# First half columns of each layer fetched at the end of the layer ahead, one scatter per sorted tile, loop counts loaded phase by phase (graph network, Trainium2)

**Profile.** The page is one execution under the profiler, slowest core; times in us unless marked ns, Lnnn a source line. Parts: engine busy times, 40 slices in busy tenths (PEclk is TensorE's granted clock), DMA queues, the critical chain, the costliest instruction groups (busy, mean ns, idle before and its releaser), DMA issues. The chain is left out here.

```text
span 3121.0 us, 48595 instructions
## 1 busy us (share of the span) xinstructions
PE 1653.9 (53%) x14526; PEld 1129.9 (36%) x14526; DVE 2021.5 (65%) x9316; ACT 846.4 (27%) x1810; POOL 1034.8 (33%) x1090
## 2 busy tenths in 40 slices
PE   1599999997999989999777870000000000000000
PEld 1499999993555545555554440000000000000000
DVE  7799999983443401112452232688888898888885
ACT  1377777760000000101011010222232222222331
POOL 6300000000000051000000056777777777777741
PEclk8799999998999999999898895555555555555555
DMA  4145545458888689885854563222222222222210
GB/s 110 57 190 230 211 196 235 200 212 308 275 280 268 197 271 314 272 275 173 326 204 178 187 217 87 54 55 55 55 54 54 55 54 55 54 55 55 52 35 14
DMA packets 227636, 485.92 MB, mean 156 GB/s; under 512 B 25664, under 2 KB 180414, under 8 KB 221062
## 3 DMA queue, kind: packets, MB, share of 16 engines
q1 hardware_dynamic: 188918, 411.27, 37.0%
q0 software_dynamic: 34624, 70.83, 9.9%
q10 hardware_dynamic: 3920, 2.03, 0.2%
HBM read 356.13 MB, written 127.95 MB: 155 GB/s over the span
## 5 line engine op out<-in xcount | busy, mean ns | idle before, releaser
L1325 PE MATMUL bank<-l_slot,parts 128*128 128x512 f16 (+2 forms) x4550 | 906.8, 358 | 42.3 <-DMA l_slot<-adj 24.3
L1677 POOL DMA_INDIRECT g_ring<-table,g_source x764 | 726.0, 950 | 261.9 <-issue 234.7
L1325 PEld LDWEIGHTS bank<-l_slot,parts 128*128 128x128 f16 x4550 | 407.6, 99 | 479.7 <-DMA l_slot<-adj 25.7
L821 ACT ACTIVATE b_batch<-bank 128x1000 f16<-128x1000 f32 (+1 forms) x400 | 393.2, 988 | 171.1 <-PE bank L860 165.7
L874 PE MATMUL bank<-b_batch,parts 128*128 128x128 f16 (+1 forms) x6250 | 401.4, 218 | 2.0 <-issue 2.0
L874 PEld LDWEIGHTS bank<-b_batch,parts 128*128 128x128 f16 x6250 | 372.1, 98 | 14.4 <-issue 2.1
L1739 ACT ACTIVATE parts<-g_ring,g_c 128x128 f32<-128x128 f32 x764 | 227.3, 386 | 411.2 <-DVE g_c L1897 411.2
L1431 DVE SCALAR_TENSOR_TENSOR l_acc<-bank,rcnt,l_acc 128x128 f32<-128x128 f32 x200 | 56.9, 344 | 425.4 <-PE bank L1336 425.4
L1487 POOL CAST place_i<-place 128x25 int32<-128x25 f32 x1 | 0.2, 205 | 979.1 <-POOLq L84 979.1
L1365 ACT ACTIVATE l_sums<-bank,unscales 128x512 f32<-128x512 f32 (+2 forms) x91 | 57.8, 635 | 935.0 <-PE bank L1325 935.0
L1913 DVE SCALAR_TENSOR_TENSOR bank<-bank,g_ab,parts 128x128 f32<-128x128 f32 x876 | 242.6, 351 | 55.0 <-ACT parts L1739 51.2
(11 more groups left out here) (298 smaller groups left out, 2112.7 us busy)
## 6 DMA issues: line engine op xcount, KB each, us to landing
l_slot<-adj SPq DMA_DIRECT2D x60, 1664.0 KB, 7.3
adj<-b_batch SPq DMA_DIRECT2D x49, 2000.0 KB, 9.7
l_slot<-adj SPq DMA_DIRECT2D x60, 1536.0 KB, 6.9
l_slot<-sum_adj SPq DMA_DIRECT2D x18, 1664.0 KB, 9.1
l_slot<-sum_adj SPq DMA_DIRECT2D x18, 1536.0 KB, 9.5
sum_adj<-b_total SPq DMA_DIRECT2D x25, 800.0 KB, 12.5
g_ring<-table,g_source POOLq DMA_INDIRECT x764, 2.6
l_column<-sum_adj SPq DMA_DIRECT2D x6, 1664.0 KB, 13.6
```

What stands on the lines that cost most here:

```text
L821: act.activation(batch[:, e, 0:n, :, at:at + 4], counts.rearrange("p n (h c) -> p h c n", h=n), ACT.Copy).then_inc(evicted, 1)
L1325: one = pe.matmul(bank, now[:, a, part, :], slot[hb % slots][:, 0:n, (a - a0) * WIDE:(a - a0 + 1) * WIDE], start=(k == 0 and a == 0 and pa ...
L1677: pool.indirect_dma_start(l.ring[:, k, t, :], None, table, bass.IndirectOffsetOnAxis(l.source[:, k, t:t + 1], 0)) \
```

**Old kernel.**

| what | value |
|---|---|
| time, median of 3 runs | 3120.44 us (3119.37 to 3120.9) |
| the profiled execution's own time, and its span | 3123.16 us, 3121.0 us |
| PE busy | 1653.9 us (53%) |
| DVE busy | 2021.5 us (65%) |
| ACT busy | 846.4 us (27%) |
| POOL busy | 1034.8 us (33%) |
| later layers, by the start of their matmuls | 728 to 1868 us |
| walk over the edges, by its first gather | from 1899 us |
| chain that ended last | POOL 23%, issue 9%, DVE 6% |

**Task.**

```python
def _rgcn_conv(h, src, dst, edge_types, W, root, bias):      # three layers
    seg = dst * R + edge_types
    sums = segment_sum(h[src], seg, N_NODES * R).reshape(N_NODES, R, -1)
    mean = sums / maximum(cnt, 1.0)
    return einsum('nrd,rde->ne', mean, W) + h @ root + bias
# one layer over the edges in both directions
out = h @ W_self.T + b_self + (segment_sum(h[src_all], dst_all) @ W_neig.T + b_neig)
# two layers of this form
def _sage_conv(x, src, dst, W_l, b_l, W_r, num_nodes):
    mean = segment_sum(x[src], dst) / maximum(deg, 1.0)[:, None]
    return mean @ W_l + b_l + x @ W_r
# last block: the edges of a node are taken one after the other
messages = mobius_add(x[src], -x[dst])
def body(out, em):
    m, idx = em
    return (out.at[idx].set(mobius_add(out[idx], m)), None)
total, _ = lax.scan(body, out0, (messages, dst))
return mobius_add(x, mobius_scalar_mul(1.0 / maximum(count, 1.0), total))
```

**Change tried.** Two tiles `ahead` (one for each of the first two half columns of a layer) live through the whole kernel; the tiles of other stages are laid over them. At the end of the stage ahead the sync queue fetches the next layer's first two half columns into them. The slots take the half columns from the third on. The keys that one layer broadcasts to all partitions are asked for after the fourth half column, not ahead of the first. Rows and features are put side by side in `table_sb` (a ScalarE copy for each group of tiles) and go out by one scatter per tile. `walk` loads a phase's loop counts when it comes to that phase.

```diff
+def fetch_ahead(sync, m, layer):
+    stream, by_tile = layer["stream"], layer["rels"] == 1
+    for k, (a0, a1) in enumerate(HALVES):
+        if layer.get("both_ways", False):
+            to = m["ahead"][k].rearrange("p (t c) -> p t c", t=HW)[:, 0:a1 - a0, :]
+            of = stream.rearrange("(t p) c -> p t c", p=P)[:, a0:a1, 0:4 * P]
+        else:
+            cols, wide = (4, P) if by_tile else (GB, NB)
+            to = m["ahead"][k].rearrange("p (b c) -> p b c", b=cols)[:, :, 0:(a1 - a0) * wide]
+            of = stream.rearrange("(b p) c -> p b c", p=P)[:, 0:cols, a0 * wide:a1 * wide]
+        sync.dma_start(to, of).then_inc(m["ahead_in"][k], 16)
...
@@ adjacency_and_first_layer, sync @@
+                    if isinstance(t, int) and t == T:
+                        sync.wait_ge(used, units_before(T))
+                        for parity in range(2):
+                            sync.wait_ge(store[parity], 2 * 32)
+                        fetch_ahead(sync, m, m["first_layer"])
...
@@ conv_layer, sync @@
-                if rank:
-                    sync.dma_start(key_all[:, :], ...).then_inc(keys_in, 16)
...
+                            if is_ahead(i, hb):
+                                continue
                             if is_past(here - slots + 1):
                                 wait_apart(sync, half_done, here - slots + 1)
...
+                            if rank and isinstance(here, int) and here == 3:
+                                sync.dma_start(key_all[:, :], ...).then_inc(keys_in, 16)
                 bodies(sync, body)
+                if following is not None:
+                    if both_ways:
+                        sync.wait_ge(column_turned, GROUPS * len(pairs))
+                    else:
+                        sync.wait_ge(half_done, 2)
+                    fetch_ahead(sync, m, following)
...
@@ conv_layer, scalar @@
+                    if root is None:
+                        act.activation(m["table_sb"][:, tiles_of(g, k), RW:TW], x_sb[:, tiles_of(g, k), :], ACT.Copy) \
+                            .then_inc(x_kept, 1)
...
@@ conv_layer, gpsimd @@
-                        pool.dma_start(table[:, t0:t1, :], m["table_sb"][:, t0:t1, :]).then_inc(tabled, 16)
+                        pool.dma_start(table[:, t0:t1, :], m["table_sb"][:, t0:t1, 0:RW]).then_inc(tabled, 16)
+                        pool.wait_ge(x_kept, g + 1)
                         for t in range(t0, t1):
                             pool.indirect_dma_start(m["sorted_rows"], sorted_at(t), m["table_sb"][:, t, :], None).then_inc(tabled, 16)
-                        for t in range(t0, t1):
-                            pool.indirect_dma_start(m["sorted_x"], sorted_at(t), x_sb[:, t, :], None).then_inc(tabled, 16)
-                    pool.wait_ge(tabled, 16 * (GROUPS + 2 * T))
+                    pool.wait_ge(tabled, 16 * (GROUPS + T))
...
@@ gyro_sum, walk @@
-            bodies = [eng.value_load(trips[0:1, g:g + 1], min_val=0, max_val=BLOCK) for g in range(NP)]
-            begins = [0] + [eng.value_load(trips[0:1, NP + g:NP + g + 1], min_val=0, max_val=BLOCK) for g in range(NP - 1)]
-            more = eng.value_load(trips[0:1, 2 * NP - 1:2 * NP], min_val=0, max_val=E // KB)
-            ended = eng.value_load(trips[0:1, 2 * NP:2 * NP + 1], min_val=0, max_val=2 * BLOCK)
-            doubled = begins[1]
+            load = lambda at, most: eng.value_load(trips[0:1, at:at + 1], min_val=0, max_val=most)
+            bodies, begins, doubled = [], [0], None
             for g in range(NP):
+                bodies.append(load(g, BLOCK))
+                if g:
+                    begins.append(load(NP + g - 1, BLOCK))
+                    doubled = begins[1]
                 with eng.If(bodies[g] > 0):
...
+            more = load(2 * NP - 1, E // KB)
+            ended = load(2 * NP, 2 * BLOCK)
```

More of the change, by code:

```diff
@@ L170, in build @@
         table = dram("table", (T * P, RW), FP)
-        sorted_rows = dram("sorted_rows", (T * P, RW), FP)
-        sorted_x = dram("sorted_x", (T * P, D), FP)
+        sorted_rows = dram("sorted_rows", (T * P, TW), FP)
         key_row = dram("key_row", (T, P), FP)
@@ L208, in build @@
         bias_2 = sb("bias_2", [P, 2, D], FP)
+        ahead = [sb(f"ahead{k}", [P, GB * HW * NB], HF) for k in range(2)]
+        ahead_in = [nc.alloc_semaphore(f"ahead_in{k}") for k in range(2)]
         with ExitStack() as for_adjacency:
@@ L211, in sb_for_adjacency @@
                 return for_adjacency.enter_context(nc.sbuf_tensor(name, shape, dtype))
-            low_t = sb_for_adjacency("low_t", [P, T, NB], HF)
-            code_t = sb_for_adjacency("code_t", [P, T, NB], HF)
+            low_t, code_t = (x[:, OH * P:OH * P + T * NB].rearrange("p (t n) -> p t n", n=NB) for x in ahead)
             rel_v = sb_for_adjacency("rel_v", [P, T, KB], HF)
-            count_to = sb_for_adjacency("count_to", [P, P, RUN], HF)
+            count_to = ahead[1][:, OH * P + T * NB:OH * P + T * NB + P * RUN].rearrange("p (n i) -> p n i", i=RUN)
             prologue(nc, A, locals())
             overflow_edges(nc, locals(), 0, R, False, rcnt, w_rel[:, 0:R])
+            first_layer = dict(stream=adj, rels=R)
             adjacency_and_first_layer(nc, locals())
@@ L236, in build @@
             if n == 5:
-                table_sb = sb("table_sb", [P, T, RW], FP)
+                table_sb = sb("table_sb", [P, T, TW], FP)
                 m["table_sb"] = table_sb
@@ L240, in build @@
             overflow_edges(nc, m, n, layer["rels"], layer.get("both_ways", False), layer["scale"], layer["w"])
-            conv_layer(nc, m, n, **layer)
+            conv_layer(nc, m, n, following=layers[n] if n < len(layers) else None, **layer)
         gyro_sum(nc, A, m)
+        FINISHED.extend(ahead_in)
         nc.clear_and_free_semaphores(list(FINISHED))
@@ L296, in prologue @@
         deviation, rstd, shift = (sb(n, [P, T], FP) for n in ("deviation", "rstd", "shift"))
-        h = sb("h", [P, T, D], FP)
+        h = m["ahead"][0][:, 0:2 * T * D].bitcast(FP).rearrange("p (t d) -> p t d", d=D)
         h_t = m["parts"][1][:, :, :, :].rearrange("p t h d -> p t (h d)").bitcast(FP)
@@ L300, in prologue @@
         most, most_all = sb("most", [P, 1], FP), sb("most_all", [P, 1], FP)
-        sizes, column = sb("sizes", [P, 3 * R + 3 + 2, D], FP), sb("column", [P, 3, D], FP)
+        sizes = m["ahead"][1][:, 0:2 * (3 * R + 3 + 2) * D].bitcast(FP).rearrange("p (n d) -> p n d", d=D)
+        column = sb("column", [P, 3, D], FP)
         bound = sb("bound", [P, 3], FP)
@@ L623, in adjacency_and_first_layer @@
     with stage(nc, "b_") as (sb, sem):
-        hot_low = sb("hot_low_b", [P, 2, OH // RUN, P, RUN], HF)
+        hot_low = [m["ahead"][k][:, 0:OH * P].rearrange("p (g n i) -> p g n i", n=P, i=RUN) for k in range(2)]
         hot_code = sb("hot_code_b", [P, 2, OH // RUN, 2 * C, RUN], HF)
@@ L703, in make_hot @@
                     shape = [rows.stop - rows.start, OH // RUN, n, RUN]
-                    dve.tensor_tensor(to[rows, k], count_to[rows, 0:n, :].unsqueeze(1).broadcast_to(shape),
+                    dve.tensor_tensor(to[k][rows] if to is hot_low else to[rows, k], count_to[rows, 0:n, :].unsqueeze(1).broadcast_to(shape),
                                       codes[rows, bass.ds(t, 1), k * OH:k * OH + OH].rearrange("p o (g i) -> p (o g) i", i=RUN)
@@ L859, in count @@
                         g, i = (v * 4 + n) // RUN, (v * 4 + n) % RUN
-                        last = pe.matmul(banks[:, at:at + 2 * C], hot_low[:, k, g, :, i], hot_code[:, k, g, :, i],
+                        last = pe.matmul(banks[:, at:at + 2 * C], hot_low[k][:, g, :, i], hot_code[:, k, g, :, i],
                                          start=True, stop=True)
@@ L1106, in conv_layer @@
 def conv_layer(nc, m, number, rels, stream, scale, w, root, bias, norm=False, rank=False, put_in_order=False,
-               both_ways=False):
+               both_ways=False, following=None):
     psum, ident, ident_h, base, x_sb = m["psum"], m["ident"], m["ident_h"], m["base"], m["x_sb"]
@@ L1134, in conv_layer @@
         if both_ways:
-            column = [sb(f"column{i}", [P, HW, 4 * P], HF) for i in range(COLUMNS)]
+            column = [x.rearrange("p (t c) -> p t c", t=HW) for x in m["ahead"]]
+            column += [sb(f"column{i}", [P, HW, 4 * P], HF) for i in range(2, COLUMNS)]
             column_in = [sem(f"column_in{i}") for i in range(COLUMNS)]
@@ L1155, in conv_layer @@
             squares = sb("squares", [P, T, D], HF)
-            pad_cleared, squared, tabled = sem("pad_cleared"), sem("squared"), sem("tabled")
+            pad_cleared, squared, x_kept, tabled = sem("pad_cleared"), sem("squared"), sem("x_kept"), sem("tabled")
             most, most_all = sb("most", [P, len(STOPS)], FP), sb("most_all", [P, len(STOPS)], FP)
@@ L1165, in conv_layer, with is_ahead, slot_at, wait_for_slot @@
             h_done_of = lambda g: (acc_read, g + 1)
+        def is_ahead(i, hb):
```

(52 more changed lines are left out.)

**Estimate beforehand.** Bounds where the change acts: TensorE's idle wait for each later layer's first half column, and GpSimd's tail with the loads behind it. Gains of 38 + 9 + 2 = 49 us take 3120 to 3071 us, range 3057 to 3090.

**After the run.** Change in run time: -1.7%.

The changed kernel takes 3065.99 us (median of 6 runs, 3063.08 to 3067.57) against 3120.57 us before (6 runs, 3119.14 to 3121.92): 54.6 us less, a ratio of 0.9825, 95% interval 0.9814 to 0.9836.

A forecast was written before the change was run, and what follows sets the result against it.

The forecast's parts named there:

- the overlap in the layer over both directions: Start of that layer: some 4 us more gained, as its slots no longer queue behind its first two columns.
- the layers' term: Starts of the five later layers: TensorE's idle time falls by 34 us, plus 4 us over both directions: 38 us.
- What stays of a layer's start: Start of each of five later layers: about 3.3 us of barrier stay, 17 us of the 51 us idle.
- GpSimd's tail: End of the last layer: seven feature scatters behind the last squares go, 9 us gained.
- Late loop counts: Start of the walk: twelve register loads move to later phases; 8 us saved, nearly all given back, 2 us gained.
- The rival: Walk's gathers: late counts make each address 0.06 us dearer, 53 us over 876 gathers, 3125 us; slower given 0.05.
- Third to fifth half column: Layer starts: still fetched behind the barrier, but hidden by two halves of matmuls, 11 to 12 us; no new wait.

**Why the prediction was right, and where its steps were off.**

The prediction was 3071 us, the kernel takes 3066.0: 54.6 us gained where 49 were forecast. Direction and place were right, and so was the mechanism of four of the five layers and of the loop counts. Two terms were off in size, and the overlap in the layer over both directions was taken wrongly. One by one, the parts of the change account for 30.7 us (early fetch, undone), 14.6 (single scatter, undone), 2.3 (late loop counts, undone) and 6.3 (order of the keys, made alone in the kernel before): 53.9 of the 54.6 us. That the layers' term came so near its forecast is in part luck, as said below.

- **Main cause, TensorE no longer waits for a layer's first half column.** With the first two half columns of each layer asked for behind the layer's barrier again, in the same tiles and the same order, the kernel took 3096.7 us, 30.7 us more, and TensorE again sat idle 8.6 to 9.4 us at each layer's start for a DMA. Another 6.3 us belong to the same place: in the kernel before, a broadcast of 1600 KB of sort keys went ahead of the first half column of one layer; put behind the fourth half column, alone, it took the kernel before from 3120.4 to 3114.1 us (2.5 to 8.1 us by the interval) and that layer's idle time from 14.11 to 9.66 us. The idle time shows 4.45 us of the 6.3; the rest is within the noise. With the early fetch the order of the keys is worth nothing (3065.4 us with the keys first, 3066.0 without). So early fetch and key order gain 30.7 + 6.3 = 37 us together, and the early fetch without the other gains them all. The forecast was 38 us.
- **What stays of a layer's start** was taken as 3.3 us for each of five layers, 17 us; it is 4.39, 2.18, 2.20, 2.30 and 1.92 us, 13.0 in all, ended by the block's start. The 3.3 us were read off the one layer where the stage ahead still stores something: too little for that layer (4.39) and too much for the other four. These 4 us more than forecast hide a shortfall of 2.4 us in the layer over both directions; the near hit of the layers' sum rests on both.
- **The step that failed: the layer over both directions was to gain 6.2 us of TensorE's idle time (9.48 less 3.3) and 4 us more, as its slots no longer queue behind its first two columns.** It is 7.8 us shorter, not 10.2. The two gains lie side by side and do not add up. VectorE has to add the columns that TensorE turned into a slot, and the slot's own half column is still asked for behind the barrier. TensorE's first wait fell from 9.48 to 2.20 us, but its second, for VectorE, rose from 3.07 to 5.85. What set this layer's pace is VectorE's wait for the slots, before and after (all waits in us, times, longest):

```profile
DVE l_slot L1405 <- DMA l_slot<-sum_adj: 23.7, 6, 13.3
```

```profile
DVE l_slot L1456 <- DMA l_slot<-sum_adj: 15.9, 5, 8.8
```

  Together they fell by 7.8 us, as much as the layer; the first alone fell by 4.5: VectorE started on its first slot 11.1 us after that slot's issue before, when a column stood in the queue ahead of it, and 7.0 us after it now. With the fetches behind the barrier again they are 23.5 us and the layer is 179.1. So by these waits the slots' sooner landing accounts for the whole gain, and TensorE's early start adds nothing to it. What the layer would take with its first slot fetched early too was not tried.
- **GpSimd's tail was put at 9 us; it is 12.8 us between the two traces and 14.6 us by the run with two scatters per tile.** The forecast counted the seven feature scatters behind the last squares. But two more of them, of the third group from the end, ran before those squares and in the same unbroken row of work. GpSimd had kept up with its groups until 1859 us, with half a microsecond of idle before each table write; then the squares of the last groups came at 1857.9, 1864.5 and 1867.9 us, faster than its 11 us of work for a group of four tiles (8 scatters of 1.26 us and a table write). The table writes of the third group from the end, before and after:

```profile
1859.12 0.79 POOL L1514 DMA_DIRECT2D table<-table_sb  x1 [0.51 <-DVE table_sb L1459]
```

```profile
1815.39 0.79 POOL L1565 DMA_DIRECT2D table<-table_sb  x1 [5.81 <-DVE table_sb L1510]
```

  From there to the end of the last scatter it takes 25.2 us before and 14.3 after: nine scatters fewer, 9 x 1.26 = 11.3 us, less a wait of 0.5 us that the faster GpSimd now has. Another 1.9 us is the time from GpSimd's last scatter to the next stage's first VectorE instruction, 6.5 us before and 4.6 now (6.5 again with two scatters). It lies in the drain that ends GpSimd's block, before and after:

```profile
L84 POOLq DRAIN  x1: 4729/4729/4729, 1885.8 to 1885.8; - x1
```

```profile
L84 POOLq DRAIN  x1: 2683/2683/2683, 1831.3 to 1831.3; - x1
```

  With two scatters per tile the drain took 4.72 us again; why it is shorter with one is open. The scatter costs GpSimd by the instruction and not by the byte: 0.96 us for a row of 528 or 512 bytes, 0.96 us for one of 1040. The Trainium skill ("DMA: Bandwidth & Descriptors", section "SWDGE vs HWDGE vs iDMA") states that GpSimd itself computes the descriptors of the DMAs it issues, one pair for each DMA op; a time of 0.96 us that does not move with the bytes is in line with this.
- **Late loop counts: forecast 2 us net, measured 2.3.** Eight microseconds were to be saved at the start and nearly all given back. The 2.3 us are the difference of two medians whose ranges overlap, so it is the traces that tell the parts. With all counts first the first gather came 8.5 us behind the stage's first VectorE instruction, with one count first 2.0: 6.5 us for 12 loads, 0.54 us each, where 0.65 was estimated. From the first gather to the end the kernel with late loads takes 4.3 us longer than the one with all counts first, and 3.0 us longer than the kernel before; at which phase's border this is lost was not looked at. The load instruction itself takes 0.28 to 0.30 us of the 0.54, and 0.15 us of it is register arithmetic. The Trainium skill ("DMA: Bandwidth & Descriptors", section "Latency and other measured facts") puts the floor of a `tensor_load` at about 600 ns; here the load, from a tile in SBUF, took half of that, and the measurement decides.
- **The rival did not come.** By it, counts loaded late would make each gather's address dearer, and the gaps of 0.30 us between the walk's 876 gathers would grow to 0.36. The gaps of 764 of them are 235.3 us, 234.7 before, and the median gather takes 944 ns in both.
- **Third to fifth half column, still asked for behind the barrier, cause no wait**, as forecast: TensorE's first 50 matmuls take 12.7 to 13.6 us, and the group from the slots has 0.0 us of idle time.
- **Why the traces show 60 us and the medians 54.6:** the profiled execution of the kernel before lies 2.6 us above its median (3123.16 against 3120.57 us), that of the changed kernel 2.9 below (3063.08 against 3065.99). Part of it is visible as chance: the second later layer took 392.4 us in the one and 390.0 in the kernel with only the keys moved, and the last matmul that builds the adjacency came at 693.7 us in the changed kernel and at 695.4 to 696.6 us in three of its variants, whose work up to there is the same.

**What to carry to other kernels.**

Where stages are divided by a barrier and a stage's first operand comes by DMA, the landing time may stand open at every start, however deep the stream is afterwards; here it was some 9 us for each of five stages. What took it away was a load issued ahead of the barrier, into tiles that both stages leave alone; the same extra tiles filled behind the barrier gave nothing. Look also at what stands in the queue ahead of the first operand: a transfer that nobody needed yet cost one layer 4.5 us of idle, free to mend by moving one line. Where two engines start on two loads, an early load for one of them gains only what the other's wait lets through. And an engine that seems hidden behind another's groups may fall behind at the end: count all the unbroken work up to its last instruction, not what stands behind the last input.

**What the runs showed that was not expected.**

**The early fetch slows the store that ends its own stage.** At the end of the adjacency stage the last 800 KB of `sum_adj` are stored behind the two fetches of the next layer; the second of these landed 16.8 us after its issue, at about 713 us, with the store issued at 709.5. In the kernel before and in the changed one (a row of the tensor's view, both from 700 us on), it took from issue to landing:

```profile
DMA to landing us min/median/max: 3.3/3.3/3.3
```

```profile
DMA to landing us min/median/max: 5.8/5.8/5.8
```

With the fetches behind the barrier again the store took 3.3 us as before, so it is the early fetch that slows it. The stage's sync program waits for the store, and this layer starts 4.39 us behind TensorE's last work and not 2. In the three variants with the early fetch the idle time was 4.77, 6.51 and 6.62 us, with that store at 6.1, 7.1 and 7.3 us. That the store is what holds the start back is read from these pairs. An order with this store ahead of the fetch was not tried.

**The slow start of each layer stays.** The view by stretches (us, then busy time of PE, PEld, DVE, ACT and POOL with their instructions, the granted TensorE clock, DMA share, GB/s) for the first two groups of the second later layer in the changed kernel:

```profile
1092.00:1104.00 12.00, 12.00 (x46) 5.00 (x45) 0.00 (x0) 0.00 (x0) 8.97 (x10) 0.81 1.02 321
1105.00:1116.00 11.00, 11.00 (x55) 5.31 (x54) 0.00 (x0) 0.90 (x2) 8.40 (x9) 1.00 1.04 337
```

Behind only 2.18 us of idle, with small matmuls and short waits ahead of it, TensorE's first 50 matmuls of 512 columns run at a mean granted clock of 0.81, part of them at the lower level (1.2 GHz), and take 13.59 us; the next 50, at 2.4 GHz throughout, take 10.96. The kernel before paid about the same after 9.65 us of idle (0.79 in its first 13 us). So the early fetch gave back the wait and not the slow start behind it, 1.7 to 2.7 us at each of the four layers that start with such matmuls. The Trainium skill ("TensorE: Matmul & The Clock Gate", section "Wait — 56ns, not 53.3ns?") gives 426.7 ns for a matmul of 512 columns at the lower level and 215.7 at the upper; the trace has 219 ns for each of the later 50.
